# Token blocks of an attention and expert layer: buffers of their own for the router's rows, the second gate in one pass, no block 64, and a new order of the work

### What is the reference?

```python
x = x + attn(layernorm(x))            # x: 2 x 8192 x 512, float32
x = x + ffn(layernorm(x))
# attn: 16 heads of D = 32, chunks of C = 64 tokens
q, k, v = x @ Wq + bq, x @ Wk + bk, x @ Wv + bv
gate  = sigmoid(silu(x @ Wg1 + bg1) @ Wg2 + bg2)      # 512 -> 16 -> 512
alpha = 0.9 * gate + 0.1
intra = softmax(causal(q @ k.T / sqrt(D))) @ v        # inside each chunk
inter_t = q_t @ S;  S = alpha_t * S + k_t (outer) v_t # over the whole sequence
out = inter + intra
# ffn: 64 experts, 8 chosen for each token, width 384, at most 256 rows for each expert
routed = sum of weight * expert(x);  shared = (silu(x @ Wg) * (x @ Wu)) @ Wd
out = routed + shared
```

### What was edited?

- The second gate: `wg2` and its input are float32r. The rows of the 16 gate units are held three times (rows 0, 32 and 64): `sg` has the high part in rows 0 and 64 and the low part in rows 32, `wg2` the high part in rows 0 and 32 and the low part in rows 64. One float32r product then sums the three split products. ScalarE makes the high part (`s1_high`), VectorE the low (`s1_low`).
- The router's rows get buffers `XB` of their own; `XT` holds only the input of the projections. `KD` shares the buffer `RI`.
- Block 64 and the load for it are gone; the last block is written out.
- New orders on PE, DVE, ACT and POOL. The first gate-and-up product stands ahead of the router; the chunks of the two values tiles are dealt out between the output units; scores of the next block stand inside the shared expert. The order of the banks changes with it.

```diff
+COPIES = (0, 32, 64)
-        wg2 = sb("wg2", [GP, DIM])
+        wg2 = sb("wg2", [GP, DIM], f32r)
+        XB = [sb(f"XB{i}", [P, KC, TB], f32r) for i in "hl"]
-        s1 = sb("s1", [GP, TB])
+        s1 = t1
+        sg = sb("sg", [GP, TB], f32r)
-        KD = sb("KD", [P, KC, TB])
+        KD = RI
...
             def gate2(t, k):
...
-                    last = nc.tensor.matmul(b[:, a * TB:(a + 1) * TB], wg2[:, m * P:(m + 1) * P], s1[:, :], start=True, stop=True)
+                    last = nc.tensor.matmul(b[:, a * TB:(a + 1) * TB], wg2[:, m * P:(m + 1) * P], sg[:, :], start=True, stop=True)
...
+            def s1_high(t):
+                act.wait_ge(s1_made.sem, t.value(s1_made))
+                act.wait_ge(g2_filled.sem, t.value(g2_filled, back=1))
+                nc.scalar.activation(sg[:, :], s1[:, :], ACT.Copy).then_inc(s1h_ready.sem, 1)
...
+            def s1_low(t):
+                dve.wait_ge(s1h_ready.sem, t.value(s1h_ready))
+                v.tensor_tensor(sg[32:64, :], s1[32:64, :], sg[32:64, :].bitcast(f32), ALU.subtract).then_inc(s1_ready.sem, 1)
...
+            v.tensor_tensor(wg2[64:96, :], wg2_f[64:96, :], wg2[64:96, :].bitcast(f32), ALU.subtract).then_inc(w_low, 1)
...
             def unpair(t):
                 pool.wait_ge(inverted.sem, t.value(inverted))
-                pool.wait_ge(kd_ready.sem, t.value(kd_ready, back=1))
+                pool.wait_ge(scored.sem, t.value(scored, back=1))
+                pool.wait_ge(ktok_filled.sem, t.value(ktok_filled, back=1))
...
+            def step(t):          # POOL
+                n = t.next()
+                rstd1(n)
+                rstd2(t, 0)
+                unpair(n)
+                rstd2(t, 1)
+                fold(n)
+                decayed_q(n)
+                decayed_k(n)
```

The new order on PE (t is the block, n the next, m the one after it):

```diff
+            def step(t):
+                scores(t, 3)
+                outputs(t, 1)
+                project(n, 1, wq, q_filled, ("Qa", "Qb"), parts=(0,))
+                project(n, 0, wk, k_filled, ("Ka", "Kb"), parts=(0,))
+                turn_out(t, 0)
+                project(n, 1, wq, q_filled, ("Qa", "Qb"), parts=(1,))
+                turn_probs(t, 2)
+                project(n, 0, wk, k_filled, ("Ka", "Kb"), parts=(1,))
+                project(n, 1, wk, k_filled, ("Ka", "Kb"), parts=(0,))
+                turn_probs(t, 3)
+                outputs(t, 2)
+                values(n, 1, chunks=(0,))
+                outputs(t, 3)
+                values(n, 0, chunks=(0,))
+                values(n, 1, chunks=(1,))
+                turn_out(t, 1)
+                values(n, 0, chunks=(1, 2, 3))
+                project(n, 1, wk, k_filled, ("Ka", "Kb"), parts=(1,))
+                x2t(t, 0)
+                x2t(t, 1)
+                values(n, 1, chunks=(2, 3))
+                gate_up(t, 0)
+                router_high(t)
+                scores(n, 0)
+                router_low(t)
+                ktok(n, 0)
+                turn_logits(t)
+                gate_up(t, 1)
+                ktok(n, 1)
+                gate_up(t, 2)
+                xt(m, 0)
+                xt(m, 1)
+                state_updates(n, 0)
+                state_updates(n, 1)
+                down(t, 0, (0, 1))
+                positions(t)
+                scores(n, 1)
+                gate1(m)
+                down(t, 1, (0, 1))
+                turn_probs(n, 0)
+                down(t, 0, (2,))
+                scores(n, 2)
+                project(m, 0, wq, q_filled, ("Qa", "Qb"), parts=(0,))
+                outputs(n, 0)
+                down(t, 1, (2,))
+                gate2(m, 0)
+                gate2(m, 1)
+                turn_probs(n, 1)
+                project(m, 0, wq, q_filled, ("Qa", "Qb"), parts=(1,))
...
-            for odd in range(PE_LOOPED, NBLK - 1):
-                step(Turn(0, odd))
-            feed(Turn(0, NBLK - 1))
+            for odd in range(48, 62):
+                step(Turn(0, odd))
+            scores(Turn(0, 62), 3)
...
+            down(Turn(0, 63), 1, (2,))
```

On DVE the new step begins like this (before, `inverse` stood behind the second of the four units):

```diff
+            def step(t):
+                decays(n)
+                softmax_b(t, 2)
+                products(n)
+                residual(t, 0)
+                decay_part(t, 3)
+                softmax_b(t, 3)
+                weights(t, 2)
+                variance2(t, 0)
+                weights(t, 3)
+                inverse(n, 0)
+                inverse(n, 1)
+                residual(t, 1)
+                variance2(t, 1)
+                values(n, 0)
+                norm2(t, 0)
+                norm2(t, 1)
+                x2t_low(t, 0)
+                x2t_low(t, 1)
...
```

More of the change, by code:

```diff
@@ L64, with jobs_back @@
           + [slice(2 * WPART + i * DIM, 2 * WPART + (i + 1) * DIM) for i in range(FC)])
[L67 to L71, removed]
+JOBS = {
[3 rows of a table added]
+ORDER = list(JOBS)
+def jobs_back(job):
+    bank, ahead = JOBS[job]
+    mine = [j for j in ORDER if JOBS[j][0] == bank]
+    at = mine.index(job)
+    for back in range(1, 3 * len(mine)):
+        turns, i = divmod(at - back, len(mine))
+        yield mine[i], JOBS[mine[i]][1] + turns - ahead
 class Event:
@@ L518, in _ @@
             fold(Turn(0, 0))
+            decayed_q(Turn(0, 0))
             decayed_k(Turn(0, 0))
-            decayed_q(Turn(0, 0))
-            rstd1(Turn(0, 1))
-            with pool.Fori(0, NBLK // 2) as pair:
+            with pool.Fori(0, 31) as pair:
                 for odd in range(2):
[L524 to L531, removed]
+                    step(Turn(pair, odd))
+            for odd in range(62, 63):
+                step(Turn(0, odd))
+            rstd2(Turn(0, 63), 0)
+            rstd2(Turn(0, 63), 1)
         @block.scalar
@@ L543, in normalise, with xt_evac @@
                 ins.then_inc(xn_ready.sem, 1)
[L545 to L551, removed]
+            def xt_evac(t, k):
+                act.wait_ge(v_filled.sem, t.value(v_filled, back=1))
+                act.wait_ge(q_filled.sem, t.value(q_filled, back=1))
+                act.wait_ge(k_filled.sem, t.value(k_filled, back=1))
+                act.wait_ge(xt_filled.sem, t.value(xt_filled, k))
+                nc.scalar.activation(XT[0][:, 2 * k:2 * k + 2, :], XT_BANK[k].rearrange("p (a b) -> p a b", a=2),
+                                     ACT.Copy).then_inc(xh_ready.sem, 1)
             def gate1(t):
@@ L601, in ot, with x2t @@
                                      ACT.Copy).then_inc(ot_evac.sem, 1)
[L603 to L608, removed]
+            def x2t(t, k):
+                act.wait_ge(gu_filled.sem, t.value(gu_filled, back=1))
+                act.wait_ge(x2t_filled.sem, t.value(x2t_filled, k))
+                nc.scalar.activation(XB[0][:, 2 * k:2 * k + 2, :], bank_of("X2Ta" if k == 0 else "X2Tb")[:, :]
+                                     .rearrange("p (a b) -> p a b", a=2), ACT.Copy).then_inc(x2h_ready.sem, 1)
             def hidden_high(t, m):
@@ L668, in _ @@
-            normalise(t.next())
-            xt_evac(t.next())
-            with act.Fori(0, NBLK // 2) as pair:
-                for odd in range(2):
[L672 to L702, removed]
+            act.wait_ge(w_low, len(staged) + 2)
@@ new lines, in step @@
+            def step(t):
+                n = t.next()
+                m = t.next(2)
+                gate1(n)
+                exp(t, 1)
+                s1_high(n)
+                gate2(n, 0)
+                gate2(n, 1)
+                ot(t, 0)
+                alpha(n)
+                exp(t, 2)
+                ot(t, 1)
+                q_evac(n, 0)
+                exp(t, 3)
+                k_evac(n, 0)
+                ot(t, 2)
+                q_evac(n, 1)
+                ot(t, 3)
+                x2t(t, 0)
+                x2t(t, 1)
+                k_evac(n, 1)
+                gu(t, 0)
+                hidden_high(t, 0)
+                lt(t)
+                ktok_evac(n, 0)
+                exp(n, 0)
+                router_exp(t)
+                gu(t, 1)
+                normalise(m)
+                ktok_evac(n, 1)
+                hidden_high(t, 1)
+                xt_evac(m, 0)
+                gu(t, 2)
+                xt_evac(m, 1)
+                hidden_high(t, 2)
@@ new lines, in _ @@
+            normalise(Turn(0, 0))
+            xt_evac(Turn(0, 0), 0)
+            xt_evac(Turn(0, 0), 1)
+            gate1(Turn(0, 0))
+            s1_high(Turn(0, 0))
+            gate2(Turn(0, 0), 0)
+            gate2(Turn(0, 0), 1)
+            alpha(Turn(0, 0))
+            q_evac(Turn(0, 0), 0)
+            k_evac(Turn(0, 0), 0)
+            q_evac(Turn(0, 0), 1)
+            k_evac(Turn(0, 0), 1)
+            ktok_evac(Turn(0, 0), 0)
+            exp(Turn(0, 0), 0)
+            normalise(Turn(0, 1))
@@ new lines, in _ @@
+            ktok_evac(Turn(0, 0), 1)
+            xt_evac(Turn(0, 1), 0)
+            xt_evac(Turn(0, 1), 1)
+            with act.Fori(0, 31) as pair:
+                for odd in range(2):
+                    step(Turn(pair, odd))
```

(257 more changed lines are left out.)

307 lines of the change are left out of this document (135 added, 172 removed), and 3 rows, old and new, of the table JOBS.

### Where does the old version spend its time?

How to read it: one execution, slowest core, us unless ns; L and a number is a source line. 1 busy time by engine, 2 the same in 40 slices (tenths; PEclk the granted TensorE clock), 3 DMA queues, 4 the chain that set the end, 5 groups by cost and what they waited for, 6 DMA issues and landing times. The chain is left out here.

```text
span 4608.7 us, 182901 instructions
## 1 busy us (share of the span) xinstructions
PE 4433.4 (96%) x74416; PEld 3859.5 (84%) x74416; DVE 3520.7 (76%) x7639; ACT 2271.6 (49%) x7475; POOL 1333.8 (29%) x1275
## 2 busy tenths in 40 slices
PE   6999999999999999999999999999999969999998
PEld 5888888888888888888888888888888769999998
DVE  5777777777777777777777777777777778888887
ACT  4444444444444444444444444444444446666665
POOL 2111111111111111222221111111111156666666
PEclk9999999999999999999999999999999989999999
DMA  2001001011010001000001000001010079999997
GB/s 67 32 31 31 31 31 36 32 35 33 31 31 32 32 31 32 32 31 31 32 32 35 31 31 32 31 31 36 32 36 32 32 242 266 270 265 270 267 267 194
DMA packets 195037, 358.24 MB, mean 78 GB/s; under 512 B 16736, under 2 KB 92896, under 8 KB 194352
## 3 DMA queue, kind: packets, MB, share of 16 engines
q1 hardware_dynamic: 160848, 269.47, 17.6%
q0 software_dynamic: 33632, 79.73, 7.8%
HBM read 243.87 MB, written 107.50 MB: 76 GB/s over the span
## 5 line engine op out<-in xcount | busy, mean ns | idle before, releaser
L591 ACT ACTIVATE PR<-PR,MX 128x64 f32<-128x64 f32 x2048 | 682.7, 335 | 736.6 <-DVE MX L1186 736.6
L477 POOL TENSOR_TENSOR RI<-PV,AL 128x512 f32<-128x512 f32 x65 | 78.7, 1212 | 2448.5 <-DVE PV L1140 2448.5
L729 PE MATMUL bank<-XTh,wsguh 128*128 128x256 f32 x1536 | 447.1, 291 | 0.1
L1678 PE MATMUL ebank<-XH,WH 128*128 128x256 f32 x1536 | 431.3, 281 | 7.3 <-DVE XL L1760 7.3
L730 PE MATMUL bank<-XTl,wsguh 128*128 128x256 f32 x1536 | 430.4, 280 | 0.0
L731 PE MATMUL bank<-XTh,wsgul 128*128 128x256 f32 x1536 | 430.4, 280 | 0.0
L1678 PE MATMUL ebank<-XH,WL 128*128 128x256 f32 x1536 | 429.8, 280 | 0.0
L1678 PE MATMUL ebank<-XL,WH 128*128 128x256 f32 x1536 | 429.6, 280 | 0.0
L1753 DVE TENSOR_TENSOR WL<-WS,WH 128x768 fp32r<-128x768 f32 (+1 forms) x455 | 370.8, 840 | 16.2
L591 ACT ACTIVATION_READ_ACCUMULATOR PR<-PR,MX 128x1 f32 x2048 | 383.0, 187 | 0.0
L1615 ACT ACTIVATE WH<-WS 128x768 fp32r<-128x768 f32 (+1 forms) x455 | 325.2, 747 | 26.6 <-DMA WS<-in_L_ffn_w_down_dram 26.6
(11 more groups left out here) (228 smaller groups left out, 13243.6 us busy)
## 6 DMA issues: line engine op xcount, KB each, us to landing
WS<-in_L_ffn_w_gate_dram SPq DMA_DIRECT2D x65, 768.0 KB
WS<-in_L_ffn_w_up_dram SPq DMA_DIRECT2D x65, 768.0 KB
WS<-in_L_ffn_w_down_dram SPq DMA_DIRECT2D x65, 768.0 KB
norm_rows<-XR SPq DMA_DIRECT2D x64, 576.0 KB, 3.5
X<-in_L_attn_x_dram SPq DMA_DIRECT2D x66, 512.0 KB, 3.7
out_dram<-X SPq DMA_DIRECT2D x64, 512.0 KB, 2.9
CR<-token_counts,count_at POOLq DMA_INDIRECT x136
XG<-norm_rows,row_at POOLq DMA_INDIRECT x132, 6.2
```

The costliest lines, as they stand in the source:

```text
L477: nc.gpsimd.tensor_tensor(inverse[:, :, 0:half], PV[:, :, :], running[:, :, HC:half:-1], ALU.mult).then_inc(folded.sem, 1)
L591: ins = nc.scalar.activation(PR[b][:, j, :], PR[b][:, j, :], ACT.Exp, bias=MX[b][:, j:j + 1], scale=1.0, accum_out=SU[b][:, j:j + 1])
L729: nc.tensor.matmul(out, sh, mh, start=first, stop=False)
L1678: last = nc.tensor.matmul(bank[HID[m]][:, a * CAP:(a + 1) * CAP], w, x[odd][:, c, :], start=(c == 0 and i == 0), stop=(c == KC - 1 and i = ...
```

### How fast was the old version?

| what | value |
|---|---|
| median of 3 runs | 4608.77 us (4606.5 to 4610.91) |
| profiled execution, its own time | 4610.58 us |
| profiled execution, span | 4608.7 us |
| TensorE (PE) busy | 4433.4 us, 96% |
| VectorE (DVE) busy | 3520.7 us, 76% |
| ScalarE (ACT) busy | 2271.6 us, 49% |
| GpSimd (POOL) busy | 1333.8 us, 29% |
| mean granted clock | 0.992 |

### What was expected?

TensorE was taken to bound the token stage, busy 980.3 of 1,000 us. From 4609 us, 54 (second gate), 28 (block 64) and 8 (order) were subtracted, giving 4519 us, range 4480 to 4570.

### Did it help?

New time over old: 0.9981, so close to no change.

| | us | ratio to the kernel before |
|---|---|---|
| kernel before, 15 runs | 4607.01 (4604.57 to 4611.02) | |
| changed kernel, 15 runs | 4598.31 (4588.24 to 4606.6) | 0.9981, 95% interval 0.9973 to 0.9989 |
| forecast | 4519 (4480 to 4570) | 0.981 |

What follows compares the result with a forecast made beforehand.

Steps and rivals of the forecast that it cites:

- the gate (54 us): Second gate on TensorE, token stage: one float32r pass takes 1.12 us instead of 1.97, 0.85 us a block, 54 us over 64.
- block 64 (28 us): Removed block 64: 46 us less TensorE work, some 18 us left as waiting in the last attention, gain 28 us.
- the order (8 us): New order in the token stage: gets back little of TensorE's 1.1 us a block of small waits, 8 us in all.
- The block of 55.6 us: Length of a token-stage block, from 864 gate-and-up products in 2,000 us at 24 a block; 54.5 us are PE work.
- The strongest way to a slower kernel: POOL's decayed queries and keys miss the next scores by 2.5 us a block: 160 us more, 4680 us; chance of slower 0.09.

### Why was the prediction wrong?

The direction was right and the size was not: the sum of the gate (54 us), block 64 (28 us) and the order (8 us) gave 90 us, and 9 came.

**The main cause.** The step that failed is the one on the order, "the new order can get back little; I take 8 us". The new order costs. With the gate's product put back to a plain float32 product alone, the changed kernel took 4675.5 us against 4611.0 of the kernel before, so all the rest of the change, the removal of block 64 included, is a loss of 68 us (ratio 1.0147), and the gate's gain of 77 us only just pays for it. Counted the other way, the kernel before with only its gate in one pass took 4569.4 us, so what else was changed costs 32 us on top of that; either way the term of 8 us has the wrong sign. Two losses of the new order were found and repaired, each in the changed kernel:

- *Rows held up by POOL, 43 us won back.* The new order puts the normalising of the rows on VectorE beside POOL's products for the decays. The operation then takes 1.32 us instead of 0.55, twice a block, and TensorE stands still for 1.2 us a block (0.17 before) at the transposes that need the rows. With POOL made to wait, and nothing else changed, the pair took 0.99 us instead of 2.56; the kernel won only 12 us (4588.3 us), as POOL's products then came late for the scores. With the operation on ScalarE, the wait fell to 0.52 us a block and the kernel took 4559.4 us; that also frees VectorE of the operation itself, and this share is not split off. The Trainium skill says this on its page "SBUF — State Buffer", section "Who interferes with whom": VectorE and GpSimd share one port pair, taken as an exclusive lock for a whole instruction by a `tensor_scalar` in its two-port mode, and its read side, against a GpSimd instruction that reads SBUF, by a VectorE operation with two SBUF inputs. The traces agree with both parts: the `tensor_scalar` took 1.32 us beside POOL's products, and the same work written with two tensor inputs 1.59 us, where a `tensor_tensor` of that size takes 0.69. That this `tensor_scalar` ran in the two-port mode is not shown by itself.
- *Rows of small products, 25 us won back.* The last score unit and the output unit behind it now stand together, 160 small products. TensorE waits there at times for 0.5 to 3 us with nothing visible to end the wait, and the granted clock fell to half behind such waits six times in the loop. With a half query product put between the two units, the kernel took 4575.8 us, with one such fall.

With both repairs at once the kernel took 4537.2 us, 63 us less than the changed kernel, so they are separate and nearly add up to their 68. That this is as much as the loss of 68 us does not make it the same time: the loss has the gain from block 64 in it, and neither repair was tried in the kernel before. A third loss was not repaired: TensorE waits 0.43 us a block, 27 us in 64, for the low part of the rows, where the kernel before shows no such wait. The hold-up does not cause it, as it stayed at 15.1 to 16.3 us in 2,000 (15.3 in the changed kernel) when POOL waited and when ScalarE made the rows.

**The gate, forecast at 54 us.** The mechanism was right, the price of a product was not. It took the mean length of a float32r record, 0.28 us, as what the product costs. Records of pipelined products overlap: in a timeline the next one starts 0.12 us later. The row of the old gate that it used showed this already, as 280 records of 388 ns are 108.6 us, and the row has 68.8 us busy. From the gate's start to the start of what follows, it went from 1.80 to 0.48 us a block, 1.32 us and not 0.85, or 84 us in 64 blocks. What arrives depends on the order: 77 us in the new one, only 41 us in the old one. There the product alone in one pass (without its low parts and the operations that make them) took 1.24 us less a block and gave 4569.4 us, and TensorE's waits for the softmax weights grew from 6.2 to 16.0 us in 2,000, which is 0.27 us of the missing 0.65 a block. That the old order was bound by TensorE at 98% busy did not mean that all work taken off it would show. The block of 55.6 us, counted from 864 records in 2,000 us, is 56.26 us by the stores, which moves the sum little.

**Block 64, forecast at 28 us.** The same wrong price made its work 46 us; with starts 0.12 us apart for the 108 products of 256 columns and 0.23 us for the 24 of 512, these and the gate are about 20 us. What came of it was read from the traces only, and not run by itself, so this term stays open. The transposes of the normalised rows run from 110.4 to 3659.2 us before and from 118.8 to 3650.8 us after, and the last small store of the stage is issued at 3682.2 and 3678.2 us. So the start lost 8 us, all that lies between won 17 (of which the 60 middle blocks, at 0.12 us, won 7), and the end lost 4: the last block's units stand alone, TensorE waits for up to 4.6 us between them, and the clock is at half for 20 us. The cause of the slower start was not tried; in it the clock is at half for 20.5 us, against 13.7 before.

**The strongest way to a slower kernel** named POOL's decayed queries and keys as 2.5 us late for the next scores, at 160 us. In the changed kernel they were 1.0 us early; they came late only when POOL was held back by 1.3 us, and then 47.8 us of waiting in 2,000 stood right there. The 2.5 us have no working, and the gate-and-up product that stands before these scores was again priced by record length: 6.7 us, where it takes 3.0 us from its first start to the next product's. The chain was rightly seen as tight, but what it did was hold up VectorE.

### What carries over to other kernels?

Price pipelined work by the distance between starts in a timeline, not by the mean length of a record. When an order is changed, look at what will then run on POOL beside each `tensor_scalar` from SBUF to SBUF and each VectorE operation with two inputs in SBUF: a chain with room of its own can still lengthen an operation on the critical path. Work taken off an engine that is 98% busy is a gain only as far as the chains behind it have room, so measure that part alone in both orders.

### What did the runs show of the hardware?

- A `tensor_scalar` of 128 x 2 elements was held up too: 962 ns on average in the changed kernel against 170 ns before, with a POOL product of 2.4 us beside it. Not every VectorE operation from SBUF to SBUF is held: `BATCH_NORM_STATS2` (128 x 512) took 0.68 us beside the same product, as it does without one.
- The held-up operation is lengthened in the record itself: it shows as busy time of VectorE (787 us of 1,000 instead of 751) and not as a wait. A rise of busy time without new work is the sign to look for.
- Some of the unexplained waits in rows of small products come back after one turn of TensorE's loop body of 16 blocks, at the same place in it: 993.4, 1891.4 and 2790.7 us in the changed kernel, 1.9, 1.2 and 2.3 us after the loop turns or ends, and 921.6, 1821.6 and 2721.9 us in the kernel before, inside the body. With the half query product between the units the blocks at these turns are still the longest of the loop (58.1, 58.0 and 62.2 us). That speaks for the supply of instructions and against data, but no run shows the supply itself. The Trainium skill's page "Runtime: NRT & Kernel Launch", section "Instruction fetch mechanics", has the cost of going on to the next block of instructions as mostly hidden; if these waits are that, up to 3 us were not.
